# Last FFN of a two-layer transformer: another place for the quantisation of the x halves and another order of tile loads and stores

### Which function is being tuned?

```python
def fp4_quant_dequant(x):                       # blocks of 16 along the last dim
    xb = x.reshape(shape[:-1] + (shape[-1] // 16, 16))
    scale = jnp.maximum(jnp.max(jnp.abs(xb), axis=-1, keepdims=True) / 6.0, 1e-12)
    idx = jnp.searchsorted(_MID, jnp.abs(xb / scale))
    return (_GRID[idx] * jnp.sign(xb / scale) * scale).reshape(shape)
def fp4_linear(x, w):
    return jnp.einsum('bsk,nk->bsn', fp4_quant_dequant(x), fp4_quant_dequant(w))
def _L1_ffn_ref(x, w_gate, w_up, w_down):       # 1024 -> 2816 -> 1024
    h = jax.nn.silu(fp4_linear(x, w_gate)) * fp4_linear(x, w_up)
    return fp4_linear(h, w_down)
...
x = x + _L1_ffn_ref(_layernorm(x, axis=-1), ...)
```

### Which lines change?

In the order of pieces, the first half of x tile t+2 comes behind h(t,4), and the second half of x tile t+1 behind h(t,1); before, both halves of tile t+1 came behind h(t,0) and h(t,2). For the first tile, the first half of x tile 1 still comes behind h(0,0). The statistics of an x tile and its reciprocal root move with its first half. The order of TensorE's groups stays as it was. SyncE issues the load of x tile t+4 right after the store of tile t that it waits for; before, the load of tile t+2 went ahead of the store of tile t.

```diff
--- before.py
+++ after.py
@@ -1260,8 +1260,12 @@
     for t in range(NT):
         for k in range(NK):
             pieces.append(("h", t, k))
-            if k in (0, 2) and t + 1 < NT:
-                pieces.append(("x", t + 1, k // 2))
+            if t == 0 and k == 0:
+                pieces.append(("x", 1, 0))
+            if k == 1 and t + 1 < NT:
+                pieces.append(("x", t + 1, 1))
+            if k == 4 and t + 2 < NT:
+                pieces.append(("x", t + 2, 0))
     groups = [("x", 0, 0), ("x", 0, 1)]
     for m in range(NT * NK + LT):
         t, k = m // NK, m % NK
@@ -1331,10 +1335,10 @@
             sp.dma_start(out=cm.wdT[0][:, ic * D:(ic + 1) * D], in_=stg_d.ap()[:, ic * 128:(ic + 1) * 128],
                          transpose=True).then_inc(wd_in[ic // 4], 16)
         for t in range(NT):
-            if t >= 2 and t + 2 < NT:
-                load(sp, t + 2)
             sp.wait_ge(ad, t + 1)
             sp.dma_start(out=y_d.ap()[rows(t), :], in_=xt[t % 4][:]).then_inc(st[t % 4], 16)
+            if t + 4 < NT:
+                load(sp, t + 4)
         for i in range(4):
             sp.wait_ge(st[i], 16 * len(range(i, NT, 4)))
 
@@ -1364,10 +1368,10 @@
         out(1)
         rstd_mean(1)
         for n in range(2, len(pieces)):
-            if n + 2 < len(pieces):
-                what, t, k = pieces[n + 2]
-                if what == "h" and k == 0 and t + 1 < NT:
-                    rstd_mean(t + 1)
+            if n + 3 < len(pieces):
+                what, t, k = pieces[n + 3]
+                if what == "x" and k == 0:
+                    rstd_mean(t)
             out(n)
 
     def vector_f1(v):
@@ -1477,10 +1481,10 @@
                 back_round(n - 1)
             if n + 1 < N:
                 front_recip(n + 1)
+            if n + 3 < N and pieces[n + 3][::2] == ("x", 0):
+                stats(pieces[n + 3][1])
             if n + 2 < N:
                 what, t, k = pieces[n + 2]
-                if what == "h" and k == 0 and t + 1 < NT:
-                    stats(t + 1)
                 if what == "h" and k == LT + 1 and t:
                     add(t - 1)
                 front_source(n + 2)
```

### Where does the old version spend its time?

One profiled execution on the slowest core, in us unless ns is written; L12 is line 12 of the kernel. 1 busy time (PEld: TensorE's weight loads), 2 busy tenths in 40 slices (PEclk: granted clock), 3 DMA queues, 4 the chain that ended last, 5 costly groups with the idle time before them and its releaser, 6 DMA issues. The chain is left out here.

```text
span 2316.4 us, 43159 instructions; the slowest of 8 cores (2294.1 to 2316.4 us)
## 1 busy us (share of the span) xinstructions
PE 2043.9 (88%) x12872; PEld 810.8 (35%) x12960; DVE 1881.5 (81%) x2603; ACT 1583.6 (68%) x1980; POOL 499.0 (22%) x374
## 2 busy tenths in 40 slices
PE   4799999999998599989999999998775999999998
PEld 2333333333322244433333333322432444444444
DVE  5759999999999578758888999881766888888886
ACT  3569999999999356559999999996652433333333
POOL 0111011100001333302323232330321222222221
PEclk9999999999999799999999999998987999999999
DMA  8642022112104433114444543325664011011100
GB/s 190 183 60 42 5 45 45 37 10 46 36 13 44 91 92 92 65 54 104 104 115 104 140 117 94 110 72 117 210 203 78 10 37 37 19 37 37 37 20 28
DMA packets 118783, 172.59 MB, mean 75 GB/s; under 512 B 71552, under 2 KB 75648, under 8 KB 118416
## 3 DMA queue, kind: packets, MB, share of 16 engines
q1 hardware_dynamic: 79296, 146.75, 21.7%
q0 software_dynamic: 39264, 23.07, 7.5%
HBM read 135.07 MB, written 43.65 MB: 77 GB/s over the span
## 5 line engine op out<-in xcount | busy, mean ns | idle before, releaser
L618 DVE TENSOR_TENSOR a_msk<-a_psS,a_emask 128x1024 f32<-128x1024 f32 x512 | 589.0, 1217 | 45.5 <-PE a_psS L795 25.9
L719 ACT ACTIVATE a_ebf<-a_msk 128x1024 bf16<-128x1024 f32 x512 | 523.5, 1050 | 31.9 <-DVE a_msk L618 13.5
L724 ACT ACTIVATE a_ebf<-a_psS 128x1024 bf16<-128x1024 f32 x512 | 502.7, 1027 | 29.9 <-PE a_psS L795 13.2
L794 PE MATMUL a_psS<-a_qb,a_kb 64*128 64x512 bf16 x1024 | 394.0, 385 | 53.7 <-DVE a_msk L618 27.7
L805 PE MATMUL a_pA<-a_ebf,c_v_all 128*64 128x512 bf16 x1024 | 397.9, 389 | 17.1 <-ACT a_ebf L719 16.8
L806 PE MATMUL a_pA<-a_ebf,c_v_all 128*64 128x512 bf16 x1024 | 399.3, 390 | 0.0
L795 PE MATMUL a_psS<-a_qb,a_kb 64*128 64x512 bf16 x1024 | 397.4, 388 | 0.0
L811 PE MATMUL a_pB<-a_ebf,c_ones 128*64 128x512 bf16 x1024 | 391.2, 382 | 0.0
L810 PE MATMUL a_pB<-a_ebf,c_ones 128*64 128x512 bf16 x1024 | 390.0, 381 | 0.6 <-ACT a_lsum L708 0.2
L764 PE MATMUL a_pj<-c_u_fm,c_wqk 128*64 128x512 bf16 x960 | 334.1, 396 | 19.7 <-DVE a_kb L602 7.8
L766 PE MATMUL a_pj<-c_u_fm,c_wqk 128*64 128x512 bf16 x960 | 335.9, 398 | 0.0
(11 more groups left out here) (165 smaller groups left out, 3398.3 us busy)
## 6 DMA issues: line engine op xcount, KB each, us to landing
a_emask<-a_gtab SPq DMA_DIRECT2D x16, 992.0 KB, 9.2
xs<-r_xt SPq DMA_DIRECT2D x30, 512.0 KB, 4.5
r_xt<-xs SPq DMA_DIRECT2D x30, 512.0 KB, 4.4
p_wch<-f_wd SPq DMA_DIRECT2D x32, 352.0 KB, 4.0
p_wch<-f_wg SPq DMA_DIRECT2D x22, 512.0 KB, 5.1
p_wch<-f_wu SPq DMA_DIRECT2D x22, 512.0 KB, 4.7
r_xt<-x SPq DMA_DIRECT2D x16, 512.0 KB, 5.2
y<-r_xt SPq DMA_DIRECT2D x16, 512.0 KB, 2.9
```

Of the source, the lines that this page charges most:

```text
L618: v.tensor_tensor(m3, p3, e3, ALU.mult).then_inc(mk, 1)
L719: s.activation(out=ebf[g % NE][:], in_=msk[g % NM][:], func=AF.Exp).then_inc(ex, 1)
L724: s.activation(out=ebf[g % NE][:], in_=psS[g % 2][:], func=AF.Exp, scale=np.float32(0.125)).then_inc(ex, 1)
L794: pe.matmul(psS[g % 2][:, 0:512], k[0:64, ksl], q[0:64, qsl], start=True, stop=True, tile_position=(0, 0))
```

### How fast was the old version?

| | before |
|---|---|
| times of three runs | 2311.85, 2314.09, 2480.4 us; median 2314.09 us |
| span of the profiled execution (slowest of 8 cores) | 2316.4 us (cores 2294.1 to 2316.4) |
| its busy shares | TensorE 88%, VectorE 81%, ScalarE 68%, GpSimd 22% |
| last FFN, steady part, 36 us from 2052 us: busy | TensorE 33.61, VectorE 30.72, ScalarE 13.28, GpSimd 9.64 us |
| the same: granted TensorE clock, share of the DMA engines | 0.95, 0.08 |
| last FFN, matmuls of gate, up and down (128x512) | mean 392, 381 and 415 ns |
| cores: mean granted clock | 0.959 to 0.970 |

### What was expected?

TensorE was taken to bound the last FFN. Later down products in tiles 1 to 13 cost +26 to +33 us, tile 0 saves 4, tile 14 about 1: +21 to +28 us, about 2338 us, range 2310 to 2356.

### What happened to the run time?

The edit cost 1.9% of the run time.

| | before | after |
|---|---|---|
| median | 2314.53 us | 2358.88 us |
| ratio, 95% interval | | 1.0192, 1.0164 to 1.0219 |
| profiled execution: span of the slowest core | 2316.4 us | 2359.1 us |
| mean granted clock of the cores over the whole span | 0.959 to 0.970 | 0.954 to 0.961 |
| interval between the down products of two tiles, tiles 1 to 13, mean | 34.2 us | 37.7 us |

The kernel got slower by 1.9%, 44 us; the interval takes in 2%. Medians are over all runs and ratios over those in which no die ran at a lower clock than the other, since a run with such a die took 2480.4 us before and 2531.87 us after. The forecast was 2338 us with a range of 2310 to 2356 us: the way was right, the size was not, since 24 us more were forecast and 44 us came, just outside the range.

A forecast was written before the change was run, and what follows sets the result against it.

The forecast's parts named there:

- the wait for the transposes of the second x half goes: Last FFN, TensorE: the second x half comes two pieces earlier, so this wait, 34.2 us in 15 waits, goes.
- a second gate, the add: Next tile's down product also waits for VectorE's add of pd; this already shows as 2.4 us in the last tile.
- an x half's turn on VectorE: Between the source of h(t,4) and the add, a whole turn for an x half comes first: 3.0 to 3.6 us.
- the down product starts 2.0 to 2.5 us later per tile: Add ends near 2029.3, down product starts at 2029.4 instead of 2026.94; tiles 1 to 13 pay +26 to +33 us.
- the base: Down product's start before the change, 2026.94, against an add that ends at 2026.07; the forecast start was 2029.4.
- the tile that was read: Tile of the kernel before whose times, source of h(t,4) at 2021.2 and down product at 2026.94, the forecast used.
- the loss by the clock stays as before: Down matmuls behind each wait still run at the lower clock, 1.5 us more than the undisturbed 1.73 us.
- tile 0, which has no add, saves 4 us: First tile of the last FFN: no add to wait for, so 4 us are saved.
- the end gives something back: End of the last FFN: tile 14 saves about 1 us.
- the load of the tile lay beside TensorE's work: The tile's DMA wait goes as well, but lay beside TensorE's work; no term in the sum.
- The strongest way to the other side: VectorE reaches the add in time; 34.2 us and 15 clock losses of 1.5 us saved: 2257 us; over 2% faster 0.05.

### Why the prediction had the way right and the size wrong

The main cause of the 44 us is where the first half of x tile t+2 stands in VectorE's fixed order: behind h(t,4) and ahead of the add of tile t-1, for which TensorE's next down product waits. The source of h(t,4), VectorE's product of its up product and SiLU, can't come before the up product. From its start to the start of the add it took 3.73 us before the change and 7.07 us after it. TensorE's wait, 2.07 us in most tiles for the transposes of the second x half, became 5.44 us for the add. With nothing changed but the add moved ahead of that x half, the wait was 2.16 us and the kernel took 1.0017 of the time before (interval 1.0001 to 1.0033) instead of 1.0192. With the x half behind h(t,5) and the add ahead of the statistics it took 0.9855 (0.9828 to 0.9882).

Core 1 began its first gate product of this FFN at 1748.57 us before and 1748.52 us after, and its span grew by 45.4 us, so that it shows where the time went: 5.25 us up to the down product of tile 1, 41.9 us in the 12 intervals from there to the down product of tile 13 (452.4 us instead of 410.5 us), less 1.7 us from there to the end. An interval grew by 3.5 us: 3.3 us between the transposes that follow gate and up of h(t,4) and the down product, 0.2 us between the down product and the next transposes; the remaining 21.50 us stayed.

- That the wait for the transposes of the second x half goes was right: 34.2 us in 15 waits became 1.5 us in 2. With the second half alone moved ahead it went as well, and the kernel took 0.9936 of the time before.
- That a second gate, the add, stands behind it and takes over was right: 2.4 us in 1 wait became 75.4 us in 15.
- That an x half's turn on VectorE, forecast at 3.0 to 3.6 us, comes before the add was right: 3.27 us. Its scaling took 1.02 us instead of 0.68 us, and ran while GpSimd multiplied another piece. On the profiled core of the kernel after, 94 scalings of 512 columns ran without such an overlap from 1760 us on and took 0.68 or 0.69 us each, and of the 16 with one 15 took 0.96 to 1.02 us. The two go together; no run changed the overlap alone.
- The forecast that the down product starts 2.0 to 2.5 us later per tile failed, and this is the largest part of the miss, some 14 us over 13 tiles. It started 3.35 us later, 9.10 us behind the eight transposes that follow gate and up of h(t,4) instead of 5.75 us. Three things are missing in the term. First, its own parts (source at 2021.2, 3.7 us to the add, 3.0 to 3.6 us for the x half, 1.2 us for the add, 0.1 us to the product at 2026.94) add up to 2.3 to 2.9 us, and with what was measured for them to 2.62 us. Second, the base: in the tile that was read the down product seems to start 0.87 us behind the end of the add, in most tiles it is 0.41 us where all eight matmuls are recorded, and 0.46 us more are lost by the change. That tile is an unusual one, with a wait of 2.52 us instead of 2.07 us, and the core that was read lacks the record of the product's first matmul, which makes up about half of the 0.46 us. Third, the statistics, which the change put ahead of the source of h(t,4), had no term: they moved that source from 0.45 us to 0.72 us behind the eight transposes, 0.27 us. Together this is 3.35 us.
- That the loss by the clock stays as before was nearly right, and its size was 1.7 us rather than 1.5 us. On core 1 it takes on average 6.85 us from the down product to the next transposes before and 7.03 us after, where it takes 5.18 us at full clock. In the kernel before, the granted clock was 1.00 over the wait and fell behind it; in a tile of the kernel after it was at 0.50, 1.2 GHz, for the last 2.8 us of the wait, for the whole down product of 3.36 us, and for part of the gate product behind it, and then 1.00 again. The Trainium skill, page "TensorE: Matmul & The Clock Gate", section "Part 1: The HAM clock gate", says that the slow level is the default and that activity releases it. The trace agrees for this tile: the clock fell while TensorE stood still and was 1.00 again while it ran the gate product.
- That tile 0, which has no add, saves 4 us failed in its sign. Its wait for the transposes of the second half of x tile 1 did go, from 4.37 us to 0.64 us. But right behind it the gate product of tile 1 waited 6.13 us for ScalarE's copy of that half. The copy is tied to the SiLU of h(t,5), and so had also moved behind the x half's iteration. The prediction looked at VectorE's order and not at ScalarE's. Of the 5.25 us up to the down product of tile 1, tile 1's own add explains 3.35 us, so that tile 0 cost 1.9 us, 5.9 us off the forecast. In later tiles this copy is hidden behind the add, and with the add moved ahead it shows as a wait of 1.43 us.
- That the end gives something back was right: tiles 14 and 15 have no x half ahead of the add, and from the down product of tile 13 to the end it takes 82.9 us instead of 84.6 us; about 1 us was forecast.
- That the load of the tile lay beside TensorE's work was right: with the order of loads and stores alone changed, the kernel took 0.9994 of the time before (0.9982 to 1.0005), while VectorE's waits for loads, 20.8 us, were gone.
- The strongest way to the other side, 2257 us with all waits gone, didn't come, since VectorE's order is fixed. Even the best order that was run, 2277.46 us in its profiled execution, keeps 1.77 us a tile for the add.

Of two changed places one was a gain and the other a larger loss. With the first half alone in its new place, loads and stores moved too, the kernel took 1.0311 of the time before, with TensorE waiting about 4.0 us for the transposes and 2.7 us for the add in a tile.

What moving the add alone gave back isn't all the add's. A tile took 34.1 us instead of 37.7 us: 3.3 us less ahead of the down product, which is the shorter wait for the add, and behind it a new wait of 1.43 us for the copy, which was made up by the clock, since that stayed at 1.00. That this kernel comes out level with the one before rests on that second part and is luck, as its waits are longer than those before.

The Trainium skill, page "Perfetto Trace Analysis", section "Optimization Strategy", tells to find the gaps of the engine that matters and the semaphore or semaphores that it waits for there. The traces agree: the wait before the transposes names one in 15 tiles, and the one behind it, the add, showed before the change in a single wait of 2.4 us in the last tile.

### What carries over to other kernels?

In a software pipeline with a fixed order, list for each in-order engine all that stands behind the place where a piece is put in, and not the piece's own consumer alone: here the add on VectorE and a copy on ScalarE both moved with it, and each holds TensorE. Where the source of a piece is bound to a product that has just been made, everything put between it and the result that the next product needs is paid in full; the place for work that has a lead is behind that result. And read a repeating stall in several tiles, at least the median of them, and on a core whose trace has all the matmuls, before taking the base of a sum from one.

### What did the runs show of the hardware beyond expectation?

The length of one wait didn't decide whether TensorE's clock fell. In the kernel before, a wait of 2.08 us, then four transposes, was followed by a granted clock of 0.50 over 3.19 us of the down product. With the add moved ahead of the x half, a wait of 2.16 us, a down product and a second wait of 1.43 us left the clock at 1.00. With the second half alone moved, waits of 2.45, 2.48 and 2.72 us were followed by down products of 1.89 us at full clock, and waits of 2.52 and 2.15 us by 2.98 and 3.03 us, at mean clocks of 0.61 and 0.60. These rows are of the kernel before:

```profile
2058.44:2060.52 2.08, 0.01 (x1) 0.03 (x1) 2.08 (x4) 0.75 (x2) 1.06 (x1) 1.00 0.00 0
2060.52:2061.11 0.59, 0.39 (x5) 0.34 (x7) 0.42 (x2) 0.05 (x1) 0.00 (x0) 0.81 0.00 0
2061.11:2064.30 3.19, 3.19 (x8) 1.21 (x8) 2.30 (x6) 1.18 (x2) 0.76 (x1) 0.50 0.91 329
```

The same section "Part 1: The HAM clock gate" of the page "TensorE: Matmul & The Clock Gate" of the Trainium skill says that the window in which activity is judged runs freely, whatever the kernel does; that would make the moment of a wait count beside its length. The rows fit this, but no run here moved the moment alone, so it stays open. In any case, the clock's loss can go with a wait that is shortened by little: in the kernel with the x half behind h(t,5), with waits of 1.77 us instead of 2.07 us, the clock was 1.00 over 460 us of the last FFN, where it was 0.95 before and 0.91 after. That is 1.7 us a tile, from 6.85 us to 5.18 us between the down product and the next transposes, and most of what that kernel gains on the one before.
